# One 128-row unit in the last split body of a mixture-of-experts stage

## The diff under test

The split body 10 (SPLIT - 1) computes its first unit only: its hidden and output matmuls, activations, the two float16 parts and the finishing operations of the second unit are left out, and the semaphores of the first count for two. The second scatter of that body adds a tile of zeros, `nothing`, set once by POOL before the first gather. The fetches of `wu`, the gathers and the transposes stay as they were. The loop over pairs of split bodies ends one turn earlier and bodies 9 and 10 are written out.

```diff
+        nothing, nothing_done = sb('nothing', [P, D], F32), sem('nothing_done')
...
-            with eng.Fori(1, SPLIT // 2) as i:
+            with eng.Fori(1, SPLIT // 2 - 1) as i:
                 body(2 * i + 1, 1, True, True)
                 body(2 * i + 2, 0, True, True)
+            body(SPLIT - 2, 1, True, True)
+            body(SPLIT - 1, 0, True, True)
             body(SPLIT, 1, False, True)
...
+        def held(j):
+
+            return 1 if isinstance(j, int) and j == SPLIT - 1 else SUB
...
-                                                in_=ys[u][:, s, :], in_offset=None, compute_op=ALU.add).then_inc(y_saved[u], 16)
-
+                                                in_=ys[u][:, s, :] if s < held(j) else nothing[:, :], in_offset=None, compute_op=ALU.add).then_inc(y_saved[u], 16)
+
+                pool.memset(nothing[:, :], 0.0).then_inc(nothing_done, 1)
+                pool.wait_ge(nothing_done, 1)
                 gather(0, 0)
...
-                        for s in range(MT // width):
+                        for s in range(held(j) if split else 1):
...
                     s, half = divmod(g, 2)
+                    if s >= held(j):
+                        return
...
-                        last.then_inc(y_ps, 1)
+                        last.then_inc(y_ps, SUB // held(j))
...
                 def finish(j, u, s, split):
 
+                    if s >= held(j):
+                        return
+                    count = SUB // held(j)
...
+                        n = P * held(j)
+                        dve.tensor_copy(hhi[u][:, 2 * g:2 * g + 2, 0:n], hr[g % 2][:, :, 0:n]).then_inc(hhi_done, 1)
                         dve.wait_ge(hhi_done, G * j + g + 1)
+                        dve.tensor_tensor(hlo[u][:, 2 * g:2 * g + 2, 0:n], hr[g % 2][:, :, 0:n], hhi[u][:, 2 * g:2 * g + 2, 0:n], ALU.subtract).then_inc(hlo_done, 1)
```

More of the change, by code:

```diff
@@ L2129, in finish @@
                         dve.wait_ge(low_done, SUB * j + s + 1)
-                        dve.scalar_tensor_tensor(out=ys[u][:, s, :], in0=p_2[s][:, D:2 * D], scalar=1.0 / WSCALE, in1=ys[u][:, s, :], op0=ALU.mult, op1=ALU.add).then_inc(sum_done, 1)
+                        dve.scalar_tensor_tensor(out=ys[u][:, s, :], in0=p_2[s][:, D:2 * D], scalar=1.0 / WSCALE, in1=ys[u][:, s, :], op0=ALU.mult, op1=ALU.add).then_inc(sum_done, count)
                     dve.wait_ge(gbp_done, SUB * j + s + 1)
                     wait(dve, y_done, SUB * (j - 1) + s + 1)
-                    dve.scalar_tensor_tensor(out=gbr[s][:, :], in0=gb(0), scalar=cst["batch"][:, 0, bass.ds(SUB * j + s, 1)], in1=gbp[s][:, :], op0=ALU.mult, op1=ALU.add).then_inc(gbr_done, 1)
+                    dve.scalar_tensor_tensor(out=gbr[s][:, :], in0=gb(0), scalar=cst["batch"][:, 0, bass.ds(SUB * j + s, 1)], in1=gbp[s][:, :], op0=ALU.mult, op1=ALU.add).then_inc(gbr_done, count)
                     dve.wait_ge(sum_done, SUB * j + s + 1)
                     dve.wait_ge(gbr_done, SUB * j + s + 1)
-                    dve.scalar_tensor_tensor(out=ys[u][:, s, :], in0=ys[u][:, s, :], scalar=gate[u][:, s:s + 1], in1=gbr[s][:, :], op0=ALU.mult, op1=ALU.mult).then_inc(y_done, 1)
+                    dve.scalar_tensor_tensor(out=ys[u][:, s, :], in0=ys[u][:, s, :], scalar=gate[u][:, s:s + 1], in1=gbr[s][:, :], op0=ALU.mult, op1=ALU.mult).then_inc(y_done, count)
                 def rows_of(j, u):
@@ L2158, in body @@
                         wait(dve, y_ps, SUB * (j - 1))
-                        dve.tensor_copy(hhi[u][:, 2 * g:2 * g + 2, :], hr[g % 2][:, :, :]).then_inc(hhi_done, 1)
+                        n = P * held(j)
+                        dve.tensor_copy(hhi[u][:, 2 * g:2 * g + 2, 0:n], hr[g % 2][:, :, 0:n]).then_inc(hhi_done, 1)
                         dve.wait_ge(hhi_done, G * j + g + 1)
-                        dve.tensor_tensor(hlo[u][:, 2 * g:2 * g + 2, :], hr[g % 2][:, :, :], hhi[u][:, 2 * g:2 * g + 2, :], ALU.subtract).then_inc(hlo_done, 1)
+                        dve.tensor_tensor(hlo[u][:, 2 * g:2 * g + 2, 0:n], hr[g % 2][:, :, 0:n], hhi[u][:, 2 * g:2 * g + 2, 0:n], ALU.subtract).then_inc(hlo_done, 1)
                         if g == 1 and has(j + 1):
```

## The program it belongs to

```python
logits = xf @ router_w + router_b
probs = jax.nn.softmax(logits, axis=-1)
topk_w, topk_i = jax.lax.top_k(probs, TOPK)            # TOPK = 2
topk_w = topk_w / jnp.sum(topk_w, axis=-1, keepdims=True)
gates = jnp.zeros((T, E)).at[jnp.arange(T)[:, None], topk_i].set(topk_w)
h = jax.nn.relu(jnp.einsum('th,ehf->tef', xf, w1) + b1)   # hid 256, F 1024
y = jnp.einsum('tef,efh->teh', h, w2) + b2
out = jnp.einsum('te,teh->th', gates, y)
x = x + gb * out
```

## Baseline

| | |
|---|---|
| median of 3 runs | 1073.55 us (1071.24 to 1073.58) |
| profiled execution | 1073.43 us |
| its span in the trace | 1071.6 us |
| PE busy in the span | 943.1 us (88%) |
| expert stage: first gather issued, first hidden matmul | 643.37 us, 651.23 us |
| first hidden matmul of body 11 | 777.8 us |
| PE busy, 700 to 760 us (split bodies) | 57.09 of 60 us, clock 1.00 |
| PE busy, 760 to 820 us | 59.31 of 60 us, clock 1.00 |
| POOL busy, 700 to 760 us | 28.80 of 60 us |
| one POOL memset of 128x256 f32 (another stage) | 0.31 us |

### Profiler output for the unedited kernel

The page is one execution under the profiler, slowest core; times in us unless marked ns, Lnnn a source line. Parts: engine busy times, 40 slices in busy tenths (PEclk is TensorE's granted clock), DMA queues, the critical chain, the costliest instruction groups (busy, mean ns, idle before and its releaser), DMA issues. The chain is left out here.

```text
span 1071.6 us, 26148 instructions
## 1 busy us (share of the span) xinstructions
PE 943.1 (88%) x7509; PEld 603.9 (56%) x7510; DVE 823.8 (77%) x2003; ACT 656.1 (61%) x1463; POOL 572.1 (53%) x582
## 2 busy tenths in 40 slices
PE   5998752699999999997688777999999999999995
PEld 3664442123333333332577336777788888888884
DVE  3677778789999999995667663777787777777773
ACT  3896776378988888886466583445444444444441
POOL 1347761737777777753766002444545445454533
PEclk9999995579999999998799697999999999999998
DMA  7126630521111111401587708988723323232322
GB/s 255 60 99 185 186 100 6 162 73 22 36 22 37 22 37 22 137 6 38 156 229 215 250 2 230 230 214 229 170 50 46 53 39 59 39 52 46 47 43 30
DMA packets 124954, 105.46 MB, mean 98 GB/s; under 512 B 17424, under 2 KB 118480, under 8 KB 124880
## 3 DMA queue, kind: packets, MB, share of 16 engines
q1 hardware_dynamic: 103024, 82.82, 25.9%
q0 software_dynamic: 20480, 20.67, 12.3%
q10 hardware_dynamic: 1376, 1.05, 0.3%
HBM read 50.13 MB, written 31.30 MB: 76 GB/s over the span
## 5 line engine op out<-in xcount | busy, mean ns | idle before, releaser
L1075 DVE TENSOR_REDUCE attend_mxh<-attend_p_a 128x1 f32<-128x512 f32 x416 | 257.1, 676 | 9.8 <-PE attend_p_a L1298 9.1
L2101 ACT ACTIVATE expert_hr<-expert_p,b1t 128x256 f32<-128x256 f32 (+1 forms) x376 | 134.1, 422 | 195.2 <-PE expert_p L2039 170.9
L1203 ACT ACTIVATE w<-attend_p_b 128x409 f32<-128x409 f32 x512 | 227.5, 515 | 37.4 <-PE attend_p_b L1312 35.4
L1994 POOL DMA_INDIRECT out_x<-expert_ys,expert_drop x72 | 125.1, 1738 | 190.5 <-DVE expert_ys L2136 136.6
L2061 PE MATMUL expert_p<-w,expert_hhi 128*128 x800 | 136.8, 273 | 0.7 <-DVE expert_ys L2136 0.3
L2039 PE MATMUL expert_p<-expert_xhi,w 128*128 128x256 f16 x800 | 136.4, 273 | 0.0
L1312 PE MATMUL attend_p_b<-attend_qb,w 64*128 64x409 f16 x512 | 130.8, 345 | 1.5 <-ACT w L1203 1.0
L1298 PE MATMUL attend_p_a<-w,attend_qa 64*128 64x512 f16 x384 | 123.5, 406 | 2.1 <-DVE attend_mxh L1075 1.3
L1984 POOL DMA_INDIRECT expert_xs<-h_d,expert_take x72 | 73.0, 1014 | 85.8 <-DVE expert_take L2140 64.8
L1338 PE MATMUL attend_p_o<-w,attend_vh 128*32 128x409 f32 x1024 | 116.4, 527 | 1.7 <-issue 0.7
L2061 PE MATMUL expert_p<-w,expert_hlo 128*128 x400 | 109.0, 273 | 0.0
(11 more groups left out here) (386 smaller groups left out, 1842.9 us busy)
## 6 DMA issues: line engine op xcount, KB each, us to landing
expert_wu<-w SPq DMA_DIRECT2D x88, 256.0 KB, 3.9
w<-in_L_ffn_w SPq DMA_DIRECT2D x30, 512.0 KB, 7.0
w<-in_L_attn_x SPq DMA_DIRECT2D x8, 512.0 KB, 10.9
q_d<-q SPq DMA_DIRECT2D x32, 128.0 KB, 1.7
k_d<-w SPq DMA_DIRECT2D x32, 128.0 KB
w<-k_d SPq DMA_DIRECT2D x32, 128.0 KB
attn_d<-zero SPq DMA_DIRECT2D x8, 512.0 KB, 5.8
route_ain<-attn_d SPq DMA_DIRECT2D x32, 128.0 KB, 3.6
```

Of the source, the lines that this page charges most:

```text
L1075: dve.tensor_reduce(mxh[q % 2][:, h, c, k:k + 1], p_a[chunk_use(q, a, h) % CB][:, :], AX, ALU.max).then_inc(a_done, 1)
L1203: act.activation(prob[:, 2 * (j % (TPB // 2)) + h, :], p_b[tile_use(p, j, h) % TB][:, 0:TOP], ACT.Exp, scale=SCALE / UNIT ** 2).then_inc(p ...
L1994: pool.indirect_dma_start(out=out, out_offset=bass.IndirectOffsetOnAxis(ap=drop[u][:, s:s + 1], axis=0), in_=ys[u][:, s, :], in_offset=Non ...
L2101: last = act.activation(hr[g % 2][:, f, rows], p_1[g][:, f, rows], ACT.Relu, bias=cst["b1t"][:, bass.ds(e[s] * FB + 2 * g + f, 1)], scale= ...
```

## Timing with the edit

New time over old: 0.9973, so close to no change.

| | before | after |
|---|---|---|
| median, 20 runs each | 1073.12 us | 1069.64 us |
| lowest to highest | 1068.78 to 1075.47 us | 1066.10 to 1072.24 us |
| ratio, 95% interval | | 0.9973 (0.9964 to 0.9982) |
| span of the profiled execution | 1071.6 us | 1067.7 us |
| PE busy in the span | 943.1 us | 935.4 us |

The change is faster by 0.27%, which is 2.9 us (1.9 to 3.9 us) of 1073.1 us. TensorE lost 7.7 us of busy time, more than double that, but only 3.4 us of it in the three bodies that the change touches (33.17 us busy there before, 29.78 us after).

The account below looks back on a forecast made before the run. The prediction took TensorE to bound the place: 1073.5 us less 5.3 us of removed matmuls, plus 1.5 us waiting for rows and 0.3 us of memset, made 1070.0 us, range 1067.6 to 1072.3 us.

Parts of the forecast that it names:

- the one with 0.42: The prediction's class for the whole kernel's time staying within 0.3% of the kernel before; chance 0.42.
- What is removed from TensorE's chain: Around the border between split and whole bodies: 2.7 us of hidden and 2.6 us of output matmuls go, together 5.3 us.
- TensorE waits about 1.5 us: At the transposes of body 13: its second gather's rows land at 790.3 us, TensorE is ready at 788.8 us.
- GpSimd's gain ahead of the second gather of body 13: GpSimd's sequence before that gather shortens only where it waited for VectorE: 2.17 us to some 0.6 us, gaining about 1.6 us.
- The gathers after body 13 in time: The next gathers should be in time, as the second unit's scatter gains as much; no further loss counted.
- The memset up to 0.3 us: At the stage's start, the memset of zeros stands ahead of the first gather and costs up to 0.3 us.
- The two bodies written out cost nothing: Writing two bodies out instead of looping them costs nothing that the prediction could see.
- GpSimd moving up with TensorE: Alternative case: GpSimd's chain moves up with TensorE, and the time is 1068.3 us; no chance of its own given.
- the slow side: At each border, written-out bodies and late rows hold TensorE until over 5.3 us are lost: about 1074.5 us; no own chance.

## Looking back

### Why the prediction was right in its total and wrong about the wait

The time was forecast at 1070.0 us and measured at 1069.64 us, with a ratio of 0.9973 (0.9964 to 0.9982) to the kernel before. Of its classes the prediction had put the most, 0.54, on faster by over 0.3%; the measured 0.27% is in the one with 0.42, and its interval reaches into both.

The main cause of what was given back is a wait of TensorE for VectorE, 1.94 us, and a drop of TensorE's clock behind it, 1.89 us in the trace. The prediction had neither: it had TensorE wait 1.5 us for gathered rows.

What is removed from TensorE's chain: right. The prediction counted 2.7 us of hidden matmuls and 2.6 us of output matmuls of the second unit. With both waits behind them moved out of the way, the stretch of three bodies took 28.65 us, where the kernel before took 33.76 us and the one with the bodies written out and nothing left out took 33.36 us: 5.1 or 4.7 us of the 5.3 us.

"TensorE waits about 1.5 us" for the rows of body 13: this step failed. These rows came later than TensorE could have used them, but in the change they held nothing up: they were there at about 788.6 us, and TensorE came to them at 790.88 us. What held it stands one step earlier. Before the output of body 11, TensorE waits for VectorE's finished rows of body 10, and VectorE does that work in its own order behind the third hidden quarter of body 11. The second unit's output quarters had stood on TensorE exactly between the hidden quarters of body 11 and that wait; with them gone TensorE arrived 2.6 us early, where only 0.8 us had been to spare (the finished rows ended at 789.2 us and the output of body 11 began at 790.0 us in the kernel before), and sat idle for 1.94 us. Behind the idle time the granted clock fell, and 24 matmuls took 1.89 us more. Together that is 3.8 us in the change's trace, not 1.5 us.

Five runs show that this wait, and not the gathered rows, is the cause. With only the output half left out the kernel gained nothing, ratio 1.0004 (0.9988 to 1.0020), with a wait of 2.0 us at the same place and the stretch 1.16 us longer than before. With only the hidden half left out, the output quarters back in their place, there was no such wait and the stretch was 3.02 us shorter, more than the 1.91 us of the whole change in its trace; the ratios, 0.9983 (0.9968 to 0.9998) and 0.9973, don't tell the two apart. With the gather of body 13 issued earlier and nothing else, the time was that of the change, 0.9977 (0.9961 to 0.9993), and a wait of 2.1 us for VectorE was still there. With VectorE's finish moved up instead, that wait was gone and the rows of body 13 bound in their turn, for 0.4 us; with both moved TensorE waited for neither and the ratio was 0.9940 (0.9918 to 0.9962).

The Trainium skill says in "PSUM — Partial Sum Buffer", section "Engine vs sequencer instructions", that VectorE's queue is strictly first in, first out and that matmuls complete in program order. The trace of the change agrees for VectorE: its finishing operations on the values of body 10 began at 782.84 us, right behind a hidden quarter that it took up at 781.51 us, though TensorE had completed these values before 779 us.

GpSimd's gain ahead of the second gather of body 13: about right in size, not in its reason. The prediction had it gain 1.6 us where it waited for VectorE, a wait that was to shrink from 2.17 to 0.6 us. The gather was issued at 785.03 us instead of 788.33 us, 3.3 us earlier, of which 1.3 us are the lead that this execution had already, so it gained 2.0 us. But the wait only shrank to 1.55 us, as the scatter then waited for the one before it to land; most of the rest are shorter operations on GpSimd, among them one gather of 1.02 us in place of 1.53 us.

The gathers after body 13 in time: right; the next bodies took 10.92 us from transposes to transposes, as before.

The memset up to 0.3 us: nearly right, 0.4 us (1.53 us from the first copy to the first gather, 1.14 us before). The two bodies written out cost nothing: right, and they saved 0.4 us in the trace; with only the memset and the written-out bodies the ratio was 1.0005 (0.9992 to 1.0018).

The two other ways: for GpSimd moving up with TensorE the prediction gave 1068.3 us, but its own terms make 1068.2 us, or 1068.5 us with the memset; the 1074.5 us for the slow side are worked out from no terms. No kernel here came out near that.

Why the total still held: in the profiled executions the stretch of three bodies got 1.9 us shorter, and 0.4 us went to the memset, which together make 1.5 us; the runs show 2.9 us (1.9 to 3.9 us). Another execution, with the gather moved, had the same wait without the drop of the clock, and there the stretch was 3.3 us shorter. If executions of the change differ in this too, their median lies between, but how often the clock falls in it wasn't measured. So the agreement of the total is in good part luck: one cause was put for another, and in the trace it cost 3.8 us where 1.5 us had been counted.

### What to carry to other kernels

Work taken from the engine that bounds a pipeline makes that engine arrive earlier at every wait behind it. Before counting the gain, list each semaphore that it waits on in the next two bodies, with the time that its release had to spare, and look at where in the releasing engine's order the release stands, and not only at the data's path; the first wait that binds can hide the next. If the gain is smaller than the work removed, move the release up in the other engine's order.

### What the runs showed of the hardware

Some 2 us of idle time on TensorE can cost as much again. After 1.94 us of idle time in the change, the following two groups of 12 matmuls took 2.26 and 2.25 us instead of 1.31 us each, with a granted clock of 0.50 from 785.8 to 789.0 us. After a wait of 2.0 us with only the output half left out they took 2.05 and 2.44 us, with 0.50 from 790 to 792 us. But after 2.06 us with the gather moved and the finish left where it was, they took 1.50 and 1.31 us, with the clock at 1.00. Two gaps of 0.4 to 0.5 us, with the finish moved, were followed by no drop.

The Trainium skill, "TensorE: Matmul & The Clock Gate", Part 1, has the low clock as the default state which activity releases, and says that how many matmuls run slow at the start of one kernel varies from run to run. The three traces fit the first: from 760 to 801 us the clock fell only behind idle time, and it came back while matmuls ran. They are of three kernels, one execution each, and so can't show the second; nearly the same wait was followed by about 1.9 us of loss in two of them and by none that the granted clock shows in the third.
